# Attention stage of a decoder layer: low parts of the attention output moved from GpSimd to VectorE, value products ahead of transposes on TensorE, normalisation steps earlier

### What does this kernel compute?

```python
scores = jnp.einsum('bhsd,bhtd->bhst', xq, keys) * scale
scores = jnp.where(causal, scores, -jnp.inf)
probs = jax.nn.softmax(scores, axis=-1)
out = jnp.einsum('bhst,bhtd->bhsd', probs, values)
...
return out @ w_o
```

### What does the change do?

The low parts of `att` are made on VectorE for all batches (in the steps of `LOW_STEP`, at the end of the step's other work), and the semaphore `att_lo2_ready` goes. The copy of a new unit into `att` waits for the high part of its pair instead of the low one, since the low part now comes earlier in the same engine's program. On TensorE the value products of a step come ahead of its transposes. The additions of the projection are made one step earlier, from the second on, and the following power (`RSTD_STEP`) and normalisation (`NORM_STEP`) two steps earlier.

```diff
@@ -247,9 +247,9 @@
         wq_first_ld, wq_ld, wq_hi_ready, wq_lo_ready = sem("wq_first_ld"), sem("wq_ld"), sem("wq_hi_ready"), sem("wq_lo_ready")
         unit_ld, s_done, nmax_ready, exp_done, rinv_ready, prob_ready = (
             sems("unit_ld", SLOTS), sem("s_done"), sem("nmax_ready"), sem("exp_done"), sem("rinv_ready"), sem("prob_ready"))
-        pT_done, pT_act, pT_dve, pv_done, att_ready, att_hi_ready, att_lo_ready, att_lo2_ready = (
+        pT_done, pT_act, pT_dve, pv_done, att_ready, att_hi_ready, att_lo_ready = (
             sem("pT_done"), sem("pT_act"), sem("pT_dve"), sem("pv_done"), sem("att_ready"), sem("att_hi_ready"),
-            sem("att_lo_ready"), sem("att_lo2_ready"))
+            sem("att_lo_ready"))
         wo_done, wo_pair, y1_part, y1_stats, y1_mv, y1_var, y1_rstd, y1_ready = (
             sem("wo_done"), sem("wo_pair"), sem("y1_part"), sem("y1_stats"), sem("y1_mv"), sem("y1_var"), sem("y1_rstd"), sem("y1_ready"))
         y1_ld, x1_stored = sems("y1_ld", 2), sems("x1_stored", 2)
@@ -326,9 +326,9 @@
 
 
         WO_STEP = 2
-        ADD_STEP = {12: (1, 0), 15: (1, 1), 21: (1, 2), 3: (2, 3)}
-        RSTD_STEP = {16: (1, 0), 4: (2, 1)}
-        NORM_STEP = {18: (1, 0), 6: (2, 1)}
+        ADD_STEP = {12: (1, 0), 14: (1, 1), 20: (1, 2), 2: (2, 3)}
+        RSTD_STEP = {14: (1, 0), 2: (2, 1)}
+        NORM_STEP = {16: (1, 0), 4: (2, 1)}
         SPLIT_STEP = {22: (0, 0), 23: (0, 1), 1: (1, 2), 5: (1, 3)}
         LOW_STEP = {23: (0, 0), 0: (1, 1), 2: (1, 2), 6: (1, 3)}
         WO_STEPS = {(0, 12): 2, (0, 14): 3, (0, 18): 0, (0, 19): 1, (0, 20): 4, (0, 21): 5, (1, 5): 6, (1, 7): 7}
@@ -858,10 +858,7 @@
                         if isinstance(b, int) and b == 0 and g < 2:
                             pe.wait_ge(r_ready, LAST_PAIRS - 1 + g)
                     if g == 0 and kt % 2 == 0 and ps == 0:
-                        if isinstance(b, int) and b == BATCH - 1 and kt:
-                            pe.wait_ge(att_lo2_ready, kt // 2)
-                        else:
-                            pe.wait_ge(att_lo_ready, 4 * b + kt // 2 + 1)
+                        pe.wait_ge(att_lo_ready, 4 * b + kt // 2 + 1)
                     if g == 0 and ps == 0:
                         if WO_TURN[kt] < WO_EARLY:
                             pe.wait_ge(wo_lo_ready, WO_TURN[kt] + 1)
@@ -893,10 +890,10 @@
                     if age == 0 and k in TURN_LAST:
                         turn_last(TURN_LAST[k])
                     project_step(b, k, age)
+                    if age or k >= PV_LAG:
+                        late(b, k - PV_LAG, weighted)
                     if age or k >= LAG:
                         late(b, k - LAG, turn_probs)
-                    if age or k >= PV_LAG:
-                        late(b, k - PV_LAG, weighted)
 
             def late(b, k, what):
 
@@ -1593,13 +1590,13 @@
                 if k % 3 == 2:
                     dve.wait_ge(pv_done, 2 * (KVH * b + unit + 1))
                     if behind:
-                        dve.wait_ge(att_lo_ready, 4 * (b - 1) + unit // 2 + 1)
+                        dve.wait_ge(att_hi_ready, 4 * (b - 1) + unit // 2 + 1)
                     nc.vector.tensor_copy(att[:, unit, :], OBANK[:, 0:SEQ]).then_inc(att_ready, 1)
 
-            def last_att_low(pair):
-                dve.wait_ge(att_hi_ready, 4 * (BATCH - 1) + pair + 1)
+            def att_low(b, pair):
+                dve.wait_ge(att_hi_ready, 4 * b + pair + 1)
                 flat = lambda w: w[:, 2 * pair:2 * pair + 2, :].rearrange("p k s -> p (k s)")
-                low(flat(att_lo), flat(att), flat(att_hi)).then_inc(att_lo2_ready, 1)
+                low(flat(att_lo), flat(att), flat(att_hi)).then_inc(att_lo_ready, 1)
 
             def add_part(b, g):
 
@@ -1640,6 +1637,8 @@
                         out_unit(b, k - OUT_LAG, age > 0)
                     elif age:
                         out_unit(b - 1, k - OUT_LAG + SUB, False)
+                    if k in LOW_STEP and LOW_STEP[k][0] <= age:
+                        att_low(b - LOW_STEP[k][0], LOW_STEP[k][1])
                     if age == 0 and k >= 6 and k % 2 == 0:
                         rope_item((k - 2) // 2)
                     if age == 1 and k == 3:
@@ -1663,7 +1662,7 @@
                     probs_out(BATCH - 1, k - LAG)
                 out_unit(BATCH - 1, k - OUT_LAG, True)
             for pair in (1, 2, 3):
-                last_att_low(pair)
+                att_low(BATCH - 1, pair)
             add_part(BATCH - 2, 3)
             normalise(BATCH - 2, 1)
 
@@ -1915,12 +1914,6 @@
                 nc.gpsimd.tensor_tensor(pr, pr, rinv[:, k % 4, 0:n].unsqueeze(2).to_broadcast([P, n, keys]), ALU.mult)\
                     .then_inc(prob_ready, 1)
 
-            def att_low(b, pair):
-                pool.wait_ge(att_hi_ready, 4 * b + pair + 1)
-                flat = lambda w: w[:, 2 * pair:2 * pair + 2, :].rearrange("p k s -> p (k s)")
-                nc.gpsimd.tensor_tensor(flat(att_lo), flat(att), flat(att_hi).bitcast(F32), ALU.subtract)\
-                    .then_inc(att_lo_ready, 1)
-
             def wq_low(dt, half):
                 one = lambda w: w[:, bass.ds(dt, 1), half * BANK:(half + 1) * BANK]
                 pool.wait_ge(wq_hi_ready, 2 * dt + half + 1)
@@ -1931,8 +1924,6 @@
                     if k in RSTD_STEP and RSTD_STEP[k][0] <= age:
                         rstd1(b - RSTD_STEP[k][0], RSTD_STEP[k][1])
                     scale_probs(b, k)
-                    if k in LOW_STEP and LOW_STEP[k][0] <= age:
-                        att_low(b - LOW_STEP[k][0], LOW_STEP[k][1])
                     if age == 0 and k >= 7 and k % 2 == 1:
                         rope_low(item_pair((k - 3) // 2))
                     if age == 0 and (0, k - 1) in WO_STEPS:
```

### What did one profiled run look like?

One profiled execution on the slowest core, in us unless ns is written; L12 is line 12 of the kernel. 1 busy time (PEld: TensorE's weight loads), 2 busy tenths in 40 slices (PEclk: granted clock), 3 DMA queues, 4 the chain that ended last, 5 costly groups with the idle time before them and its releaser, 6 DMA issues.

```text
span 1274.7 us, 25314 instructions
## 1 busy us (share of the span) xinstructions
PE 1250.8 (98%) x8230; PEld 1057.4 (83%) x8230; DVE 876.3 (69%) x2491; ACT 530.4 (42%) x1597; POOL 524.8 (41%) x448
## 2 busy tenths in 40 slices
PE   8999999999999999999999999999999999999997
PEld 6888889998778888888877887888888888888886
DVE  7999999566778878878866974353543536566564
ACT  4131203456777787787750223342523433110110
POOL 3512122368666776776740000535433450222221
PEclk9999999998999999999999999999999999999999
DMA  8165436573964444444441224024152419222221
GB/s 283 69 215 169 159 110 218 152 206 110 218 193 126 124 143 125 125 138 130 125 159 64 69 67 167 16 96 169 66 199 66 178 32 352 99 81 84 99 92 57
DMA packets 135450, 170.43 MB, mean 134 GB/s; under 512 B 36688, under 2 KB 100176, under 8 KB 134736
## 3 DMA queue, kind: packets, MB, share of 16 engines
q1 hardware_dynamic: 135376, 169.47, 41.7%
HBM read 112.80 MB, written 56.62 MB: 133 GB/s over the span
## 4 chain that ended last, share of the span: by engine, by line
PE 74%; issue 12%; DVE 5%; POOL 4%; DMA 2%; SPq 2%; ACT 1%; POOLq 0%; DVEq 0%; ACTq 0%
PE bank L872 13%; PE bank L681 12%; PE bank L683 12%; PE bank L682 12%; PE bank L809 6%; PE bank L794 5%; PE bank L767 5%; POOL x2b L2005 3%; PE bank L837 3%; PE bank L732 2%; PE bank L991 1%; PE bank L841 1%; DVE bits L1491 1%; PE bank L763 1%; DMA vv<-v_scr 1%
## 5 line engine op out<-in xcount | busy, mean ns | idle before, releaser
L1915 POOL TENSOR_TENSOR prob<-prob,rinv 128x512 f32<-128x512 f32 x192 | 206.7, 1078 | 150.3 <-DVE rinv L1580 150.2
L1196 ACT ACTIVATE prob<-bank,nmax 128x256 f32<-128x256 f32 (+1 forms) x512 | 212.1, 431 | 77.9 <-DVE nmax L1572 71.7
L1572 DVE CUSTOM_DVE_ANT_0 bank<-bank,mask 128x256 f32<-128x256 f32 (+1 forms) x512 | 170.1, 385 | 36.6 <-PE bank L794 26.3
L809 PE MATMUL bank<-ident,prob 128*128 128x128 f32 x768 | 115.9, 274 | 2.2 <-POOL prob L1915 1.5
L809 PEld LDWEIGHTS bank<-ident,prob 128*128 128x128 f32 x768 | 94.9, 141 | 26.4 <-POOL prob L1915 3.3
L1196 ACT ACTIVATION_READ_ACCUMULATOR prob<-bank,nmax 128x1 f32 x512 | 109.8, 215 | 0.0
L872 PE MATMUL bank<-wo_hi,att_hi 128*128 128x512 f32 x256 | 104.5, 408 | 2.6 <-issue 2.6
L794 PE MATMUL bank<-k,q 96*128 96x256 f32 (+1 forms) x512 | 104.4, 306 | 2.2 <-DMA vv<-v_scr 2.2
L1731 DVE SCALAR_TENSOR_TENSOR k_lo<-bank,bA,k_hi 128x512 fp32r<-128x512 f32 x32 | 24.0, 752 | 115.2 <-ACT k_hi L1329 114.7
L681 PE MATMUL bank<-f_hi,x2T_hi 128*128 128x512 f32 x256 | 101.0, 395 | 0.8 <-DVE x2T_lo L1427 0.8
L872 PE MATMUL bank<-wo_lo,att_hi 128*128 128x512 f32 x256 | 101.6, 397 | 0.0
(11 more groups left out here) (203 smaller groups left out, 3167.3 us busy)
## 6 DMA issues: line engine op xcount, KB each, us to landing
q<-qk_scr SPq DMA_DIRECT2D x192, 128.0 KB, 2.4
x_st<-x_scr SPq DMA_DIRECT2D x32, 512.0 KB, 3.9
qk_scr<-rot SPq DMA_DIRECT2D x60, 256.0 KB, 2.6
xc_in<-x_cols SPq DMA_DIRECT2D x32, 256.0 KB, 4.8
y<-x SPq DMA_DIRECT2D x16, 512.0 KB, 3.5
x_scr<-y SPq DMA_DIRECT2D x16, 512.0 KB, 2.7
cx_in<-ctx_in SPq DMA_DIRECT2D x16, 512.0 KB, 4.8
x_scr<-x_st SPq DMA_DIRECT2D x16, 512.0 KB, 3.2
```

The lines of the kernel that those rows point to most:

```text
L809: mm = nc.tensor.transpose(tb[:, at * P:(at + 1) * P], prob[:, k % 4, c:c + P], ident[:, :])
L1196: mm = nc.scalar.activation(prob[:, k % 4, i * keys:(i + 1) * keys], SBANK[pos][:, i * keys:(i + 1) * keys], ACT.Exp, bias=nmax[:, k % 4, ...
L1572: mm = nc.vector.tensor_tensor_reduce(part, part, mask[:, 2 * P - keys:2 * P], 1.0, BIGGEST, ALU.add, ALU.min, nmax[:, k % 4, i:i + 1])
L1915: nc.gpsimd.tensor_tensor(pr, pr, rinv[:, k % 4, 0:n].unsqueeze(2).to_broadcast([P, n, keys]), ALU.mult)\
```

### What were the times without the change?

| | |
|---|---|
| time, median of 3 | 1274.69 us (1274.25 to 1276.45) |
| the profiled execution | 1276.45 us, span 1274.7 us |
| TensorE (PE) busy | 1250.8 us, 98% |
| VectorE (DVE) busy | 876.3 us, 69% |
| ScalarE (ACT) busy | 530.4 us, 42% |
| GpSimd (POOL) busy | 524.8 us, 41% |
| granted TensorE clock, mean | 0.996 |

### Did it help?

The kernel now needs 0.69% more time.

| | before | after |
|---|---|---|
| time, median | 1274.47 us (4 runs) | 1283.81 us (4 runs) |
| ratio | | 1.0069, 95% interval 1.0052 to 1.0087 |
| the profiled execution, span | 1274.7 us | 1282.0 us |

What follows compares the result with a forecast made beforehand. TensorE, busy in all 200 us of the full attention stretch, was taken as the bound, gaining only by a denser queue. 3 us at batch 1's start and 1.3 us from gaps: 1274.7 less 4.3 gives 1270.4 us, range 1265 to 1277.

Steps and rivals of the forecast that it cites:

- the slack would shrink but not run out: Softmax chain, attention stage: VectorE's four added subtractions, 2.7 us in a batch of about 48 us, would still fit.
- earlier additions and normalisations do nothing in the full stretch: Attention stage, 380 to 580 us: earlier additions and a GpSimd queue without low parts gain nothing.
- The start of batch 1: First output projection: low part on VectorE removes 2.55 us idle and probably the slow clock, 6 us at most, 3 net.
- the slow clock: Start of batch 1: granted clock at 0.50 for about 7 us, costing another 3.4 us, probably removed.
- later loads that may swallow some of the gain: After the start of batch 1: later loads may take some more of the gain; no separate size given.
- The wait forecast for the transposes afterwards: Start of batch 1: next step's maxima chain about 2 us later, so following transposes wait 1 to 2 us.
- The gap before the value products: TensorE, value products' weights: first gap may hide behind 512-column projections; a fifth of 0.1 us for 64 units, 1.3 us.
- The rival: VectorE's late maxima make transposes wait 0.8 us in each of 7 batches, start gives nothing: 1280 us; slower given 0.16.

### Why was the prediction wrong?

**The main cause of the measured loss.** The change puts about 3.1 us of low parts a batch on VectorE, whose maxima gate the exponents, and moves additions and normalisations ahead of the maxima of the steps that matter. ScalarE works in order: its copy of finished transposes stood behind exponents that waited for late maxima, and TensorE needs this copy. In one traced step ScalarE idled 1.54 us, the copy ended at 470.42, and TensorE idled 1.02 us until 470.48. A batch took 49.67 us instead of 48.09. With only ScalarE's copy put ahead of the exponents in every third step, and every engine's work otherwise as in the changed kernel, the time was 1274.74 us instead of 1283.81, and a batch 48.33 us. That run shows the cause.

**The step that failed: that the slack would shrink but not run out.** The prediction took VectorE's sum (162 of 200 us busy, 2.7 us more in a batch of 48) as room enough. The path that ended last was maxima, exponents, then the copy queued behind them on ScalarE, then the next transposes or value products. On it the kernel before had 0.11 us left in step 7 of the 24 of a batch (copy ended at 470.25, transposes began at 470.36). A TensorE that is busy in all 200 us shows that nothing was late, not by how much. The low parts on VectorE alone cost 1.1 us a batch (1280.29 us against 1275.94). Their size was also a little short: in a batch of the changed kernel they took 0.67, 0.93, 0.69 and 0.84 us, 3.1 us and not 2.7.

**The step that failed with it: that earlier additions and normalisations do nothing in the full stretch.** Alone they took the kernel from 1275.94 to 1281.49 us, 0.8 us a batch. In that run most of it was the projection waiting 0.47 us for a low part on GpSimd, which had itself waited for VectorE's variance. In the changed kernel, where the low parts are not on GpSimd, the normalisation of 0.81 us stood right ahead of the maxima of the step whose copy TensorE waited for. Put back to the old steps, the wait went from 1.0 to 0.5 us there, a new one of 0.85 us came three steps on, and the time was 1283.31 us, near the 1283.81 us of the whole change. The losses of the parts do not add: 0.3 us a batch for the new order, 0.8 for the steps and 1.1 for the low parts, together 2.2, against 1.6 measured.

**The start of batch 1: right in kind and near the size counted.** Moving the low part to VectorE was to save most of 2.55 us idle and of the slow clock, 3 us net. With the low parts alone moved, the kernel was 2.5 us ahead at the value products of the 16th unit, and the granted clock stayed at 1.00 there. In the whole change the first projection began at 305.42 instead of 308.79 us, and the lead at the same place was 4.7 us (4.2 us without the 0.4 us by which the new order moves the mark itself). Part of that belongs to the new order, which alone was 2.2 us ahead there, although its projection still stood idle 3.40 us. The prediction had named later loads that may swallow some of the gain: scores waited for the loads of the values 2.2 us before, 1.4 us in the changed kernel, 2.9 us with the low parts alone moved and 3.4 us with ScalarE's copy ahead, which was only 1.9 us ahead. What sets these waits was not tested. The granted clock, 0.50 from 308 to 314 us before, was low only from 308 to 312 us after (columns: stretch, its length, TensorE busy, clock, DMA share, GB/s):

```profile
308.00:310.00 2.00, 1.68 (x8) 0.62 0.00 0
310.00:312.00 2.00, 2.00 (x9) 0.53 0.59 197
```

One detail was misread: the high part at 304.77 us was that of the second pair. The first pair's was made at 297.86, so VectorE made its low part at 302.91 us, not at 305.5. The wait forecast for the transposes afterwards came, at 1.76 us.

**The gap before the value products: closed as counted, but without a gain.** Where the value products found their copy ready, the stretch from the last projection matmul before them to the first one behind them took 2.00 us instead of 2.05. That is 0.05 us a unit, 3 us over 64 units if nothing waited; the prediction counted 1.3. Alone, though, the new order came out at 1278.00 us against 1275.45, with an interval that includes no change (0.9998 to 1.0027), and a traced batch was 0.27 us longer. There the value products waited 0.17 us for ScalarE's copy in step 19, and the projection's first matmuls of two pairs began later, behind weight loads that waited 0.21 and 0.33 us for low parts from GpSimd. The new order brings TensorE sooner to operands that had little margin.

**The rival.** The stated way to lose, VectorE delivering maxima so late that TensorE waits in 7 batches, was right in kind and half the size: it had 0.8 us a batch and nothing won at the start for 1280 us, where 1.6 us a batch were lost after a start that did win. It had the transposes waiting. With the old order on TensorE they did, 0.60 us in step 7; in the changed kernel the value products took the wait, both for the same copy on ScalarE, which the prediction does not name.

### What carries over to other kernels?

Before work is moved onto an engine that is off the critical path, measure at each step how long before its use every product of that engine and of the engines behind it was ready; busy shares don't say it, and a bottleneck engine without idle time may be running on 0.1 us. Follow each in-order queue, also for short operations that have nothing to do with the moved work but stand behind something that waits for it. If such an operation's input is ready earlier, putting it ahead of the waiting one can undo the loss: here it gave back 9 us and left the kernel level with the one before (1274.74 against 1275.94 us, an interval that includes no change), so that the move as a whole won nothing.

### What did the hardware show that had not been expected?

VectorE's low part of 0.67 us took 2.22 us when it began at 305.15 us, while a GpSimd subtraction ran from 304.45 to 306.82 us; it ended at 307.37, about 0.55 us after GpSimd's. Both read two inputs from SBUF. This is what the Trainium skill states in "SBUF — State Buffer", section "SBUF: two separate sides": the port pair that the two engines share is an exclusive lock for such operations, and the one that comes second is blocked until the first ends. The trace agrees, and so do others: the low part at 470.97 us took 0.84 us and ended 0.54 us after GpSimd's scaling of 470.23 to 471.27. With VectorE's low part first, at 454.88 us, GpSimd's scaling at 455.05 took 1.40 us instead of its usual 1.04. The median low part of the changed kernel took 0.69 us.

TensorE's granted clock fell to half while its rows show no idle time. In the stage after the attention it ran 16 matmuls of one column and 16 whose weights have two columns, from 738.63 to 741.46 us:

```profile
738.63 1.94 PE L975 MATMUL bank<-ones,b_rows 2*128 2x1 f32 x16
...
741.97 0.62 PE L683 MATMUL bank<-wq_hi,wk_lo 128*128 128x512 f32 x1
742.39 0.63 PE L681 MATMUL bank<-wq_hi,wk_hi 128*128 128x512 f32 x1
```

From 742 us the clock was at 0.50 (1.2 GHz), matmuls of 512 columns started 0.42 us apart instead of 0.23, and 1.6 us were lost. The same sequence in the kernel before kept its clock at 1.00. Of the other kernels only the one with the new order alone showed the same dip. The other seven traces kept 1.00. So 1.6 of the 7.3 us between the profiled executions are this dip, and 5.7 us were lost by the last unit of the attention. Why the clock fell in two of nine traces stays open.
